# Queries ahead of the key stacks: a reorder in two cross attentions of a four-layer decoder kernel

### Which function is being tuned?

```python
def _L0_xattn_ref(q, k, v, Wq, bq, Wk, bk, Wv, bv, Wo, bo):   # 16 heads of 8, 256 tokens
    qh = (q @ Wq + bq).reshape(b, s, H, HD).transpose(0, 2, 1, 3)
    kh = (k @ Wk + bk).reshape(b, s, H, HD).transpose(0, 2, 1, 3)
    vh = (v @ Wv + bv).reshape(b, s, H, HD).transpose(0, 2, 1, 3)
    scores = jnp.einsum('bhqd,bhkd->bhqk', qh, kh) * HD ** (-0.5)
    scores = jnp.where(causal, -jnp.inf, scores)
    attn = jax.nn.softmax(scores, axis=-1)
    out = jnp.einsum('bhqk,bhkd->bhqd', attn, vh)
    return out.transpose(0, 2, 1, 3).reshape(b, s, DIM) @ Wo + bo
...
# layer 1: the same with an added mask in place of the causal one, and no biases
x = x + _L0_xattn_ref(_layernorm(x, axis=-1), ctx_1024, ctx_1024, ...)
...
x = x + _L1_xattn_ref(_layernorm(x, axis=-1), ctx_1024, ..., mask_SxS2_fk0)
```

### Which lines change?

In both cross attentions the query projection, with its wait for the normalised tokens, moves ahead of the wait for the split keys and of the first two key stacks. VectorE splits the queries ahead of its copy of key stack 1. In layer 0 the run of `keep_warm` matmuls ahead of this goes from 33 to 15; in layer 1 it stays at 12.

```diff
@@ TensorE, layer 0
                 norm_variance(pe, 2)
-                keep_warm(pe, 33, 3)
+                keep_warm(pe, 15, 3)
+                pe.wait_ge(normed, 3)
+                project(pe, "x0_q", XN, QUERIES_AT, queries_projected)
                 pe.wait_ge(keys_split, 2)
                 stack(pe, 0)
                 stack(pe, 1)
-                pe.wait_ge(normed, 3)
-                project(pe, "x0_q", XN, QUERIES_AT, queries_projected)
                 stack(pe, 2)
                 stack(pe, 3)
                 stack_by_part(pe, 4, 0)
@@ TensorE, layer 1
                 keep_warm(pe, 12, 3)
+                pe.wait_ge(normed, 6)
+                project(pe, "x1_q", XN, QUERIES_AT, queries_projected)
                 pe.wait_ge(keys_split, 6)
                 stack(pe, 16)
                 stack(pe, 17)
-                pe.wait_ge(normed, 6)
-                project(pe, "x1_q", XN, QUERIES_AT, queries_projected)
                 stack(pe, 18)
                 stack(pe, 19)
                 keep_warm(pe, 5, 7)
                 stack_by_part(pe, 20, 2)
@@ VectorE, layer 0
                 norm_scale(dve, 2, PS[:, CENTRED, 0:T], XN[:, :])
+                split_queries(dve, 0, QUERIES_AT, C("x0_qb"))
                 copy_stack_by_vector(dve, 1)
-                split_queries(dve, 0, QUERIES_AT, C("x0_qb"))
                 copy_stack_by_vector(dve, 3)
@@ VectorE, layer 1
                 norm_scale(dve, 5, PS[:, CENTRED, 0:T], XN[:, :])
+                split_queries(dve, 2, QUERIES_AT, C("zero"))
                 copy_stack_by_vector(dve, 17)
-                split_queries(dve, 2, QUERIES_AT, C("zero"))
                 copy_stack_by_vector(dve, 19)
```

### What does the profiler show before the change?

The page is one execution under the profiler, slowest core; times in us unless marked ns, Lnnn a source line. Parts: engine busy times, 40 slices in busy tenths (PEclk is TensorE's granted clock), DMA queues, the critical chain, the costliest instruction groups (busy, mean ns, idle before and its releaser), DMA issues.

```text
span 393.2 us, 8721 instructions; the slowest of 8 cores (388.4 to 393.2 us)
## 1 busy us (share of the span) xinstructions
PE 353.6 (90%) x2881; PEld 246.9 (63%) x2881; DVE 172.2 (44%) x471; ACT 174.4 (44%) x395; POOL 35.0 (9%) x100
## 2 busy tenths in 40 slices
PE   1979989889998989999999889999998999888896
PEld 1757755667664466765786677877664575444574
DVE  1432383264458325852133333535265247774322
ACT  1476255264337523441565322252157245866231
POOL 0620000042010010000011000000101020110000
PEclk9999999999999999999699999999999999999999
DMA  6999940000000000000000000000000000000000
GB/s 157 336 300 218 353 164 2 2 2 0 2 0 3 3 2 0 2 3 2 0 3 0 3 0 2 2 0 3 0 3 2 2 0 3 3 2 2 2 2 13
DMA packets 4634, 15.63 MB, mean 40 GB/s; under 512 B 651, under 2 KB 2603, under 8 KB 3952
## 3 DMA queue, kind: packets, MB, share of 16 engines
q1 hardware_dynamic: 4592, 15.08, 13.0%
HBM read 14.95 MB, written 0.13 MB: 38 GB/s over the span
## 4 chain that ended last, share of the span: by engine, by line
PE 75%; DVE 10%; issue 7%; ACT 5%; DMA 2%; DVEq 0%; SPq 0%; ACTq 0%; POOL 0%; POOLq 0%
PE banks L381 12%; PE banks L468 8%; PE banks L652 4%; PE banks L762 4%; PE banks L562 3%; PE banks L776 2%; PE banks L797 2%; DVE maxima L944 2%; PE banks L393 2%; PE banks L386 2%; PE banks L645 2%; PE banks L1055 2%; PE banks L1108 2%; PE banks L1122 2%; DMA constants<-in_consts 2%
## 5 line engine op out<-in xcount | busy, mean ns | idle before, releaser
L381 PE MATMUL banks<-constants 128*128 128x256 bf16 x665 | 86.8, 278 | 0.4 <-ACT arena L1756 0.4
L381 PEld LDWEIGHTS banks<-constants 128*128 128x128 bf16 x665 | 65.6, 100 | 16.8 <-issue 3.5
L886 ACT ACTIVATE arena<-banks 128x512 f32<-128x512 f32 x80 | 44.7, 595 | 25.8 <-PE banks L679 22.2
L944 DVE TENSOR_REDUCE maxima<-banks 128x2 f32<-128x512 f32 x73 | 47.1, 687 | 16.9 <-PE banks L562 11.8
L562 PE MATMUL banks<-key_stacks,query_stacks 64*128 64x256 bf16 x192 | 34.4, 267 | 1.2 <-ACT query_stacks L531 0.4
L652 PE MATMUL banks<-query_stacks,key_stacks 64*128 64x256 bf16 x192 | 30.1, 266 | 4.3 <-DVE maxima L944 3.1
L652 PEld LDWEIGHTS banks<-query_stacks,key_stacks 64*128 64x128 bf16 x192 | 14.2, 94 | 17.4 <-issue 17.0
L762 PE MATMUL banks<-arena,values_and_ones 128*32 128x256 f32 (+1 forms) x304 | 22.6, 381 | 0.0
L389 ACT ACTIVATE squared_tokens<-banks 128x256 f32<-128x256 f32 x13 | 5.0, 384 | 39.3 <-PE banks L386 39.3
L468 PE MATMUL banks<-query_parts,query_selectors 128*128 128x256 bf16 x144 | 20.7, 276 | 1.2 <-DVE query_parts L441 0.6
L531 ACT ACTIVATE query_stacks<-banks 128x512 bf16<-128x512 f32 (+1 forms) x26 | 13.4, 530 | 17.0 <-PE banks L468 16.7
(11 more groups left out here) (553 smaller groups left out, 632.7 us busy)
## 6 DMA issues: line engine op xcount, KB each, us to landing
weights<-in_w SPq DMA_DIRECT2D x2, 1378.0 KB, 27.1
weights<-in_w SPq DMA_DIRECT2D x1, 1636.0 KB, 20.3
weights<-in_w SPq DMA_DIRECT2D x1, 1635.5 KB, 14.3
alibi_offsets<-in_offsets SPq DMA_DIRECT2D x2, 512.0 KB
weights<-in_w SPq DMA_DIRECT2D x1, 962.0 KB, 25.3
weights<-in_w SPq DMA_DIRECT2D x1, 961.5 KB, 22.9
key_selectors<-in_kselect SPq DMA_DIRECT2D x1, 768.0 KB, 8.8
query_selectors<-in_qselect SPq DMA_DIRECT2D x1, 768.0 KB, 9.0
```

Of the source, the lines that this page charges most:

```text
L381: nc.tensor.matmul(PS[:, bank, 0:T], ONES16[:, 0:128], ONES16[:, 0:T], start=True, stop=True)
L886: nc.scalar.activation(PT[:, n % 8, :], turned_bank(n), ACT.Exp, scale=scale).then_inc(heads_raised, 1)
L944: last = nc.vector.tensor_reduce(top, source.rearrange("p (q k) -> p q k", q=TT), AX.X, ALU.max)
```

### What were the times without the change?

| what | value |
|---|---|
| measured time, median of 3 runs (lowest, highest) | 396.49 us (396.38, 396.58) |
| time of the profiled execution | 394.73 us |
| its span on the slowest core (core 7) | 393.2 us |
| spans of the 8 cores | 388.4 to 393.2 us |
| granted TensorE clock, mean of the span: core 7, core 4 | 0.991, 1.000 |
| span of core 4 | 388.4 us |
| busy share on core 7: TensorE matmul, VectorE, ScalarE, GpSimd | 90%, 44%, 44%, 9% |
| share of TensorE in the chain that ended last | 75% |
| all `keep_warm` matmuls (L381) | 665, 86.8 us busy |
| handover, next normalisation on VectorE (ends 76.50) to the matmul that waits for it (76.64) | 0.14 us |

### What was predicted before the run?

The prediction took TensorE's own order, with its chain of waits, as the bound. Layer 0 gaining 2.05 us and layer 1 losing 0.28 summed to -1.77 us, giving 394.7 us, range 393.4 to 396.1.

### What happened to the run time?

New time over old: 0.993, so faster.

| what | before | after |
|---|---|---|
| measured time, median | 396.51 us (396.38 to 396.58, 4 runs) | 393.93 us (392.89 to 394.13, 4 runs) |
| ratio, with its 95% interval | | 0.993 (0.9912 to 0.9948) |
| span of the slowest core in the profiled execution | 393.2 us | 392.2 us |
| its mean granted TensorE clock | 0.991 | 0.987 |
| `keep_warm` matmuls (L381) | 665, 86.8 us | 647, 86.6 us |

The kernel is 2.58 us faster in the time. In two later rounds of runs, on which the experiments stand, the kernel before took 396.18 and 396.37 us. The medians include four slow runs, in which one die stood at a lower clock (409.13 us with the shorter warm-up alone, 426.16 with the reorder alone, 404.21 with the change and the bias products spread out, 416.66 of before), while the ratios leave them out; without them the medians are 392.99, 396.51, 393.86 and 396.36 us.

What follows compares the result with a forecast made beforehand.

Steps and rivals of the forecast that it cites:

- the main step: Layer 0: 15 warm-up matmuls in place of 33 move TensorE earlier; the reorder alone would be worth little.
- The first query stack of layer 0: Layer 0 on TensorE: predicted to start at 43.62 in place of 45.32, 1.70 us earlier.
- the projection, put at 0.43 us: Layer 0: the query projection, starting at 40.47, was predicted to hold TensorE for 0.43 us.
- Layer 0 gains 2.05: Layer 0 cross attention: 1.70 us from the earlier first query stack plus 0.35 us from the query stacks, 2.05 us gained.
- the queries being split earlier: First two layer-0 query stacks: took 2.00 us against 1.52 on ready data; 0.35 of the 0.48 us expected back.
- from there on the order of work is that of before, only earlier: Work after the changed parts: predicted to keep its order and the summed gain of 1.77 us, giving 394.7 us.
- Layer 1 loses 0.28: Layer 1: projection starts at 145.55, where key stacks started at 145.27; everything on TensorE behind it 0.28 us later.
- The sum: Both layers together: -2.05 + 0.28 = -1.77 us, predicted time 394.7 us.
- The clock: Slowest core: one more clock drop would outweigh the gain, about 399 us; slower by over 0.2% had chance 0.06.
- missed by every core: Granted clock on all cores: if every core missed the drop, the time would fall far below the forecast.
- One drop was priced at 4.8 us: Granted clock: core 4 at 1.000 took 388.4 us, core 7 at 0.991 393.2 us; the 4.8 us between priced one drop.

### Why was the prediction right, and which terms were off?

The main cause of the outcome is that 18 of the 33 warm-up matmuls in layer 0 are gone, not that the queries come first. That is 1.3 us less work in all, and a clock drop at 190 us that is half as long on the slowest cores. With the warm-up cut alone and the old order the kernel took 393.08 us against 396.18 of before; with the reorder alone and the full warm-up it took 396.64. The tokens that TensorE needs were ready 1.8 us before the warm-up ended, and the keys earlier still, so the work behind it could start as soon as it was cut.

The prediction was 394.7 us with a range of 393.4 to 396.1, and the time was 393.93. The direction held, and so did the main step, that the shorter warm-up moves TensorE and the reorder alone is worth little. Several terms were off, and in part they cancelled. Point by point:

- The first query stack of layer 0 was to start 1.70 earlier: it started 1.60 earlier, measured from the variance matmul. The term that was off is the projection, put at 0.43 us by its hold on TensorE between two stacks. Coming out of a wait it held it for 0.50 (41.60 to 42.10 us).
- "Layer 0 gains 2.05", with 0.35 of it from the queries being split earlier: the lead was 1.91 us at the first matmul of the heads (0.31 more than at the query stack) and 1.67 by the end of the attention (33.03 to 31.36 us). The early split did close the gap in the query stacks (2.00 to 1.52 us), but a lead at the first stack isn't a lead at the end of 16 heads. With the warm-up cut alone, 1.96 us at the first query stack became 1.71 at the end, and with the reorder alone the closed gap left 0.07. The step that failed is that "from there on the order of work is that of before, only earlier". Half of the 0.24 us that the change loses in the heads is gone by the third query stack (8.52 us behind the variance matmul in place of 10.31, a lead of 1.79); what gives it back isn't isolated.
- "Layer 1 loses 0.28": it lost 0.37 at the first query stack and 0.35 up to the feed-forward. That the projection would wait for the tokens was foreseen (TensorE sat idle for 0.44 us ahead of it); the rest is again the projection, 0.51 us out of a wait. With the change in layer 0 alone this loss was gone.
- The sum was -1.77 us; in work it came to -1.31 (150.45 to 149.14 us from the layer-0 keys to the layer-1 feed-forward).
- The clock was named as the strongest way to slower (and, missed by every core, as a way far below), and had no term in the sum. It acted for the change. Before, TensorE ran at 1.2 GHz for 6.9 us from about 190 us on in the slowest cores, which cost 3.3 us; with the change for about 3.4 us, which cost 1.7. Against that, seven cores of 8 dropped at 248 us (three of before), which cost the slowest 0.9 us. That the shorter warm-up goes with the shorter drop rests on counts: 10 of 24 profiled cores had the long drop with 33 warm-up matmuls, none of 24 with 15.
- One drop was priced at 4.8 us, the span of core 7 (393.2 us) less that of core 4 (388.4). That was too much: the long drop cost 3.3, and 1.3 of the 4.8 lie ahead of the layer-0 keys, which core 7 copied at 37.95 us and core 4 at 36.69, with no drop on either up to there.
- On the slowest core, from the layer-0 keys to the last instruction, before took 350.07 us and after 348.03. Of these 2.04 us about 1.3 are work, 1.6 the shorter drop, and 0.9 go back at 248 us. The time moved by 2.58 us; the interval of the ratio, 0.9912 to 0.9948, begins at 2.1, and the 0.5 us between are not assigned. The start of the kernel, which the change doesn't touch, varied more than that from core to core: with a short clock drop at 24 to 33 us the stretch from the first matmul to the layer-0 keys took 31.3 us in the median of 29 profiled cores, and 29.6 without one (35 cores).

So the prediction came near the time partly by luck: the work gave 0.5 us less than forecast, and the clock, which it hadn't counted, gave more than that back. The reorder itself was a loss in work, 149.14 us with it and 148.82 without it up to the layer-1 feed-forward. Undone in layer 1 alone, the kernel took 392.93 us, and undone everywhere, with the warm-up still short, 393.08, against 393.93; the intervals of the three ratios overlap, so in the time that loss is likely and not shown.

That a clock drop isn't the program's alone is seen in the kernel before: in one execution core 7 was granted 0.58 in the stretch from 189 to 197.2 us and core 4 1.00. The Trainium skill, in "TensorE: Matmul & The Clock Gate", Part 1 ("What's actually happening"), says that the activity monitor's gate passes either half of the clock pulses or all, and that its window runs freely and doesn't start anew with the kernel. The traces agree with both: in the eight profiled executions only 0.50 and 1.00 were granted, and equal instructions met the drop on some cores and not on others.

The same page of the Trainium skill, in "Wait — 56ns, not 53.3ns?", gives the start-to-start time of warm back-to-back matmuls as columns / 2.4 GHz plus about 2.5 ns, by which 256 columns take an estimated 109.2 ns. The trace agrees: 33 warm-ups span 3.77 us, of which the last takes 0.27, so (3.77 - 0.27) / 32 = 0.109 us.

### What carries over to other kernels?

Look first at whether the warm-up in front of a wait outlasts it: here the producer was done 1.8 us before the warm-up, and cutting the warm-up to the wait gained 1.96 us at the next stacks and 1.71 by the end of the attention. Time an order change beside it by itself. Put independent work that is ready (here the stacks of keys) ahead of an operand that comes later, since a projection that waits holds up everything behind it: in layer 1 that cost 0.35 us. And take the granted clock by stage and by core into the sum: with 1.3 us less work upstream, a drop at 190 us was half as long on the slowest core (1.6 us back), and another at 248 us took 0.9.

### What did the runs show of the hardware that was not expected?

- Matmuls with one column keep TensorE busy by the profile and still preceded a fall of the clock from 2.4 to 1.2 GHz: 24 of them in a row, over 2.7 us on a core that kept its clock; on another a pair of matmuls behind them took 1.06 us in place of 0.60. With a 256-column matmul behind each no core dropped there, and the kernel before went from 396.37 to 394.05 us. Whether it takes the wide matmul between them or only the eight more of them isn't shown.
- The eight further matmuls in that edit were free: 8.66 us for the stretch against 8.71 at best before. From the first bias product to the projection behind them, 12 pairs each with a wide matmul took 2.98 us (189.87 to 192.85 on core 2), and 12 pairs with four wide ones behind them 3.03 (186.87 to 189.90 on core 4 of the kernel before). A pair took 0.22 us without the wide matmul and 0.25 with it.
- Taking a drop away can bring another. In the kernel with the change and this edit the drop at 190 us was gone, the one at 245 us lengthened to 6.8 us of 1.2 GHz on seven of 8 cores, and the time stayed at 394.02 us. In the kernel before the same edit left no drop at 245 us. On core 6 of the change narrow matmuls (33 and 4 columns) stand from 245.40 to 248.55 us ahead of that drop too; spreading those wasn't tried.
- The low clock has a different price in each stage: about 3.4 us of it cost 1.7 us at 190 us and 0.9 to 1.2 at 248 us, so cores with the same mean clock (0.987 on the slowest of both kernels) don't lose the same time.
- With the bias products spread out in the kernel before, the largest span fell from about 394.8 to 391.9 us in the median, but the time only by 2.3 us. In every other kernel here the time was 1.5 to 1.6 us above the largest span, and in that one 1.5 to 2.7; what fills it is open.
